# Contiguous stores and single strided loads of the x0 columns, an earlier gather order, and two reordered VectorE chunks in a DLRM tower with three CIN layers

### Which function is being tuned?

```python
e = jnp.stack([tbl_0[ids[:, 0]], ..., tbl_38[ids[:, 38]]], axis=1)      # (1024, 39, 16)

def cin_layer(X0, Xi, W, b):                                            # 128 outputs
    Wr = W.reshape(H, F0, Fi)
    return jnp.einsum('hjk,bjd,bkd->bhd', Wr, X0, Xi) + b[None, :, None]

Xi, res = e, []
for W, b in ((W0, b0), (W1, b1), (W2, b2)):
    Xi = cin_layer(e, Xi, W, b)
    res.append(Xi.sum(axis=2))
z = jnp.concatenate(res, axis=1)                                        # (1024, 384)
h = jnp.maximum(jnp.concatenate([z, dense_ctx], 1) @ W_top1 + b_top1, 0.0)   # 512
h = jnp.maximum(h @ W_top2 + b_top2, 0.0)                               # 256
y = h @ W_top3
```

### What was edited?

The gathered rows of a super-block from 2 on lie in another order: partition p, gather g now hold consecutive rows of the scratch tensor, so a partition's gathers are stored as one contiguous run. A store of a super-block is 2 DMAs instead of 3, and the second covers 80 partitions for the wrap-around rows. The loads of `x_left` and of the two parts of `prod` are one DMA each instead of three, with the rows of the 126-partition tiles ordered window first and copy second (the weights and the on-chip shift matrices follow). A new tile `x_rows`, loaded by one more DMA, feeds the transposes that read `x_left` before. In block 0, the 8 gathers of super-block 3 are issued as 5 ahead of the first fold and 3 after it, where they stood as 4, 2, 1 and 1 around four folds. SyncE issues the 8 DMAs of the first `x_diag` after the load of super-block 3 instead of before its store. VectorE takes chunks 2 and 4 of block 0 ahead of `x1_low(1)`, and `sum_x1(1)` after chunk 5.

```diff
--- before.py
+++ after.py
@@ -31,7 +31,7 @@
 WINDOWS = FP + 2
 K0 = R_TILE * WINDOWS
 EXT = WINDOWS + RS - 1
-EXTRA = EXT - FP
+EXTRA_PARTS = 80
 FIRST_TILES = [TILES, TILES, 3, 3, 3, 3, 3]
 
 
@@ -50,8 +50,8 @@
 
 
 SUPER_B = [BLOCK_B * n for n in SUPER_BLOCKS]
-FIELDS = [P // b for b in SUPER_B]
-GATHERS = [-(-FP // f) for f in FIELDS]
+GATHERS = [-(-FP * b // P) for b in SUPER_B]
+ROW_PARTS = [FP * b // g for b, g in zip(SUPER_B, GATHERS)]
 
 FIRST_ROWS = 5
 SHARED = 2
@@ -59,7 +59,7 @@
 BANDS = 5
 FIRST_GATHER = [FIRST_ROWS + sum(GATHERS[MADE:s]) for s in range(SUPERS + 1)]
 LATE_GATHERS = [8, 5, 4, 4, 3, 3, 3, 2]
-FIRST_LATE = [4, 2, 1, 1, 0]
+FIRST_LATE = [5, 3, 0, 0, 0]
 
 GC = F + 1
 BD_W = BLOCK_B * GC
@@ -143,7 +143,7 @@
     AX = mybir.AxisListType
 
 
-    cols_dram = [nc.dram_tensor(f"x0_columns{s}", (EXT * COLS[s] // D, D), f32)[:, :] for s in range(SUPERS)]
+    cols_dram = [nc.dram_tensor(f"x0_columns{s}", ((ROW_PARTS[s] + EXTRA_PARTS) * GATHERS[s], D), f32)[:, :] for s in range(SUPERS)]
 
     ctx = ExitStack()
     with ctx:
@@ -163,8 +163,8 @@
         b_cin, b_cin16 = sb("b_cin", [P, 2]), sb("b_cin16", [P, 2])
 
         bias_start, field_start = sb("bias_start", [P, H]), [sb(f"field_start{i}", [P, H]) for i in range(2)]
-        ident, shifted = sb("ident", [FP, 2, FP]), sb("shifted", [FP, TILES, R_TILE, WINDOWS])
-        thrice = sb("thrice", [FP, R_TILE, WINDOWS])
+        ident, shifted = sb("ident", [FP, 2, FP]), sb("shifted", [FP, TILES, WINDOWS, R_TILE])
+        thrice = sb("thrice", [FP, WINDOWS, R_TILE])
         bands, same_row = sb("bands", [P, BANDS, FP]), sb("same_row", [P, BLOCK_B, 1])
         row_of = sb("row_of", [P, P // BLOCK_B, BLOCK_B])
         emb_first, spread_rows = sb("emb_first", [P, FIRST_ROWS, D]), sb("spread_rows", [P, FIRST_ROWS, BLOCK_B, D])
@@ -173,6 +173,7 @@
         ids_sb, idx = sb("ids_sb", [P, 2, FIRST_GATHER[-1]], i32), sb("idx", [P, FIRST_GATHER[-1]], i32)
         emb = [sb(f"emb{s}", [P, GATHERS[s], D]) if s >= MADE else emb_first for s in range(SUPERS)]
         x_left = [sb(f"x_left{i}", [K0, MAX_COLS]) for i in range(2)]
+        x_rows = [sb(f"x_rows{i}", [FP, MAX_COLS]) for i in range(2)]
         prod = [sb(f"prod{i}", [K0, TILES * MAX_COLS]) for i in range(2)]
         x1_hi = [sb(f"x1_hi{i}", [P, MAX_COLS], f32r) for i in range(2)]
         x1_lo = [sb(f"x1_lo{i}", [P, MAX_COLS], f32r) for i in range(2)]
@@ -214,6 +215,7 @@
         gathered = [sem(f"gathered{s}") for s in range(SUPERS)]
         cols_stored = [sem(f"cols_stored{s}") for s in range(SUPERS)]
         left_loaded = [sem(f"left_loaded{s}") for s in range(SUPERS)]
+        x_rows_loaded = [sem(f"x_rows_loaded{s}") for s in range(SUPERS)]
         x_loaded = [sem(f"x_loaded{s}") for s in range(SUPERS)]
         x_rest_loaded = [sem(f"x_rest_loaded{s}") for s in range(SUPERS)]
         diag_loaded = [sem(f"diag_loaded{i}") for i in range(2)]
@@ -261,7 +263,7 @@
                 nc.vector.wait_ge(x_loaded[s], X_LOADED)
                 nc.vector.wait_ge(left_ready, s - MADE + 1)
             elif t == FIRST_TILES[s]:
-                nc.vector.wait_ge(x_rest_loaded[s], 16 * R_TILE)
+                nc.vector.wait_ge(x_rest_loaded[s], 16)
             n = COLS[s]
             nc.vector.tensor_tensor(tiles_of(s, t, 1), left_bank[0:K0, 0:n], tiles_of(s, t, 1),
                                     ALU.mult).then_inc(prod_ready, 1)
@@ -270,45 +272,42 @@
 
             engine.wait_ge(prod_ready, TILES * s + t + 1)
 
-        X_LOADED = 16 * R_TILE
+        X_LOADED = 16
         DIAG_LOADED = 16 * BLOCK_B
         TOP_LOADED = 16 * 7
-        STORES = {}
+        COLS_STORED = 16 * 2
 
         @block.sync
         def _(sp):
-            def store_fields(s, first, count, fields, row, semaphore):
-
-                parts, b = fields * SUPER_B[s], SUPER_B[s]
-                to = cols_dram[s][row * b:row * b + count * parts, :].rearrange("(g p) d -> p g d", p=parts)
-                sp.dma_start(to, emb[s][0:parts, first:first + count, :]).then_inc(semaphore, 16)
-                STORES[s] = STORES.get(s, 0) + 16
-
             def store_cols(s):
 
                 sp.wait_ge(gathered[s], 16 * GATHERS[s])
-                for row, n in ((0, FP), (FP, EXTRA)):
-                    whole, rest = divmod(n, FIELDS[s])
-                    store_fields(s, 0, whole, FIELDS[s], row, cols_stored[s])
-                    if rest:
-                        store_fields(s, whole, 1, rest, row + whole * FIELDS[s], cols_stored[s])
+                at = 0
+                for parts in (ROW_PARTS[s], EXTRA_PARTS):
+                    to = cols_dram[s][at:at + parts * GATHERS[s], :].rearrange("(p g) d -> p (g d)", g=GATHERS[s])
+                    sp.dma_start(to, emb[s][0:parts, :, :].rearrange("p g d -> p (g d)")).then_inc(cols_stored[s], 16)
+                    at += parts * GATHERS[s]
 
             def load_x(s):
 
 
-                sp.wait_ge(cols_stored[s], STORES[s])
+                sp.wait_ge(cols_stored[s], COLS_STORED)
                 sp.wait_ge(l0_done, TILES * (s - 1))
-                cols = cols_dram[s].rearrange("(f b) d -> f (b d)", b=SUPER_B[s])
-                (rs, _), (one, n) = cols.ap
-                for i in range(R_TILE):
-                    left = bass.AP(tensor=cols.tensor, offset=cols.offset, ap=[[rs, WINDOWS], [one, n]])
-                    sp.dma_start(x_left[s % 2][WINDOWS * i:WINDOWS * (i + 1), 0:n], left).then_inc(left_loaded[s], 16)
+                cols = cols_dram[s]
+                (_, _), (one, _) = cols.ap
+                rs, n = COLS[s] * one, COLS[s]
+                left = bass.AP(tensor=cols.tensor, offset=cols.offset, ap=[[rs, WINDOWS], [0, R_TILE], [one, n]])
+                sp.dma_start(x_left[s % 2][:, 0:n], left).then_inc(left_loaded[s], 16)
                 for t, count, loaded in ((0, FIRST_TILES[s], x_loaded[s]),
                                          (FIRST_TILES[s], TILES - FIRST_TILES[s], x_rest_loaded[s])):
-                    for i in range(R_TILE if count else 0):
-                        right = bass.AP(tensor=cols.tensor, offset=cols.offset + (TILES * i + t) * rs,
-                                        ap=[[rs, WINDOWS], [one, count * n]])
-                        sp.dma_start(tiles_of(s, t, count)[WINDOWS * i:WINDOWS * (i + 1), :], right).then_inc(loaded, 16)
+                    if count:
+                        right = bass.AP(tensor=cols.tensor, offset=cols.offset + t * rs,
+                                        ap=[[rs, WINDOWS], [TILES * rs, R_TILE], [one, count * n]])
+                        sp.dma_start(tiles_of(s, t, count), right).then_inc(loaded, 16)
+                if s - 2 >= MADE:
+                    sp.wait_ge(xs_ready, s - 1)
+                rows = bass.AP(tensor=cols.tensor, offset=cols.offset, ap=[[rs, FP], [one, n]])
+                sp.dma_start(x_rows[s % 2][:, 0:n], rows).then_inc(x_rows_loaded[s], 16)
 
             def load_diag(first, s):
 
@@ -342,9 +341,9 @@
 
             store_cols(2)
             load_x(2)
-            load_diag(0, MADE - 1)
             store_cols(3)
             load_x(3)
+            load_diag(0, MADE - 1)
             load_diag(2, 2)
             store_cols(4)
             load_x(4)
@@ -402,8 +401,7 @@
                     .then_inc(semaphore, 16)
 
             def gather(s, i):
-                parts = SUPER_B[s] * min(FIELDS[s], FP - i * FIELDS[s])
-                gather_rows(emb[s][0:parts, i, :], FIRST_GATHER[s] + i, gathered[s])
+                gather_rows(emb[s][0:ROW_PARTS[s], i, :], FIRST_GATHER[s] + i, gathered[s])
 
             for i in range(FIRST_ROWS):
                 gather_rows(emb_first[:, i, :], i, first_gathered[i])
@@ -496,7 +494,7 @@
 
             def copy_left(s):
 
-                act.wait_ge(left_loaded[s], 16 * R_TILE)
+                act.wait_ge(left_loaded[s], 16)
                 wait_product(act, s - 1, TILES - 1)
                 nc.scalar.copy(left_bank[0:K0, 0:COLS[s]], x_left[s % 2][:, 0:COLS[s]]).then_inc(left_ready, 1)
 
@@ -689,10 +687,10 @@
             dve.wait_ge(ident_made, 2)
             eyes = ident[:, :, :].rearrange("p a b -> p (a b)")
             (row, parts), (one, _) = eyes.ap
-            copies = bass.AP(tensor=eyes.tensor, offset=eyes.offset, ap=[[row, parts], [0, R_TILE], [one, WINDOWS]])
+            copies = bass.AP(tensor=eyes.tensor, offset=eyes.offset, ap=[[row, parts], [one, WINDOWS], [0, R_TILE]])
             nc.vector.tensor_copy(thrice[:, :, :], copies).then_inc(thrice_made, 1)
             shifts = bass.AP(tensor=eyes.tensor, offset=eyes.offset,
-                             ap=[[row, parts], [one, TILES], [TILES * one, R_TILE], [one, WINDOWS]])
+                             ap=[[row, parts], [one, TILES], [one, WINDOWS], [TILES * one, R_TILE]])
             nc.vector.tensor_copy(shifted[:, :, :, :], shifts).then_inc(shifted_made, 1)
             for par in range(2):
```

(22 more changed lines are left out.)

### What does the profiler show before the change?

One profiled execution on the slowest core, in us unless ns is written; L12 is line 12 of the kernel. 1 busy time (PEld: TensorE's weight loads), 2 busy tenths in 40 slices (PEclk: granted clock), 3 DMA queues, 4 the chain that ended last, 5 costly groups with the idle time before them and its releaser, 6 DMA issues.

```text
span 194.0 us, 3056 instructions; the slowest of 8 cores (189.8 to 194.0 us)
## 1 busy us (share of the span) xinstructions
PE 183.2 (94%) x824; PEld 140.8 (73%) x824; DVE 143.0 (74%) x454; ACT 100.6 (52%) x327; POOL 129.5 (67%) x137
## 2 busy tenths in 40 slices
PE   6989978899499999999999999999999999999995
PEld 2478957588267767778777777877786887888994
DVE  7243889968548489969599999799878899894000
ACT  2022548548224484548484645675465766763013
POOL 6783745989998588989888848467364768661000
PEclk9987699999759999999999999999999999999999
DMA  4398528225812671024930249239920000000000
GB/s 54 71 251 222 159 30 176 40 23 127 198 19 23 142 180 14 8 23 82 199 63 2 23 55 225 50 104 321 331 57 5 13 0 2 0 2 3 0 0 0
DMA packets 16875, 16.00 MB, mean 82 GB/s; under 512 B 12251, under 2 KB 14178, under 8 KB 16730
## 3 DMA queue, kind: packets, MB, share of 16 engines
q1 hardware_dynamic: 15514, 15.48, 34.1%
q0 software_dynamic: 1344, 0.33, 2.0%
HBM read 15.03 MB, written 0.44 MB: 80 GB/s over the span
## 4 chain that ended last, share of the span: by engine, by line
PE 72%; issue 7%; DMA 6%; ACT 5%; POOL 4%; SPq 2%; DVE 2%; another core or an unknown queue 1%; POOLq 0%
PE t_bank L798 45%; PE x_bank L777 12%; PE g_bank L817 5%; PE g_bank L934 4%; DMA prod<-x_columns 2%; ACT w_hi L479 2%; DMA prod<-w_b 2%; POOL fold L441 2%; PE t_bank L919 2%; ACT scaled L511 2%; POOL emb L400 2%; DMA emb<-table,idx 1%; DVE acc L639 1%; SPq L284 1%
## 5 line engine op out<-in xcount | busy, mean ns | idle before, releaser
L511 ACT ACTIVATE scaled<-t_bank,x_scale 128x128 f32<-128x128 f32 x256 | 73.1, 371 | 43.1 <-PE t_bank L798 41.8
L639 DVE SCALAR_TENSOR_TENSOR acc<-t_bank,x_scale,acc 128x128 f32<-128x128 f32 x320 | 88.6, 341 | 9.2 <-PE t_bank L798 7.5
L798 PE MATMUL t_bank<-w_hi,x_hi 128*128 128x512 f32 (+1 forms) x160 | 76.1, 476 | 1.7 <-ACT scaled L511 1.7
L798 PE MATMUL t_bank<-w_hi,x_lo 128*128 128x512 f32 (+1 forms) x160 | 63.2, 395 | 0.0
L798 PE MATMUL t_bank<-w_lo,x_hi 128*128 128x512 f32 (+1 forms) x160 | 62.9, 393 | 0.0
L441 POOL TENSOR_TENSOR fold<-fold,scaled 128x512 f32<-128x512 f32 x30 | 38.9, 1297 | 20.1 <-ACT scaled L511 19.1
L400 POOL DMA_INDIRECT emb<-table,idx x37 | 37.0, 999 | 10.1 <-issue 3.3
L798 PEld LDWEIGHTS t_bank<-w_hi,x_hi 128*128 128x128 f32 x160 | 30.7, 192 | 12.3 <-issue 3.2
L777 PE MATMUL x_bank<-prod,w_sum 126*128 126x384 f32 (+2 forms) x98 | 34.0, 465 | 4.3 <-DVE prod L266 3.5
L798 PEld LDWEIGHTS t_bank<-w_lo,x_hi 128*128 128x128 f32 x160 | 30.6, 191 | 9.5 <-issue 0.6
L798 PEld LDWEIGHTS t_bank<-w_hi,x_lo 128*128 128x128 f32 x160 | 30.5, 191 | 6.9 <-DVE x_lo L612 0.3
(11 more groups left out here) (87 smaller groups left out, 119.0 us busy)
## 6 DMA issues: line engine op xcount, KB each, us to landing
prod<-x_columns SPq DMA_DIRECT2D x12, 252.0 KB
w<-w_t SPq DMA_DIRECT2D x1, 2496.0 KB, 11.5
prod<-x_columns SPq DMA_DIRECT2D x12, 189.0 KB
g_all<-w_t SPq DMA_DIRECT2D x3, 512.0 KB, 4.5
top<-w_top SPq DMA_DIRECT2D x1, 768.0 KB, 12.6
x_left<-x_columns SPq DMA_DIRECT2D x12, 63.0 KB
g_all<-w_t SPq DMA_DIRECT2D x1, 704.0 KB
emb<-table,idx POOLq DMA_INDIRECT x37
```

The lines of the kernel that those rows point to most:

```text
L511: last = nc.scalar.activation(scaled[n % SCALED_BUFFERS][a][:, i * H:(i + 1) * H], t_bank[(CHUNKS * n + c) % T_BANKS][:, i * H:(i + 1) * H ...
L639: nc.vector.scalar_tensor_tensor(total, t_bank[(CHUNKS * n + c) % T_BANKS][:, x * H:(x + 1) * H], x_scale[:, n, j:j + 1], total if e >= CH ...
L798: last = nc.tensor.matmul(bank[:, 0:w], x[s % 2][:, cols], wt[:, fields], start=(i == 0), stop=(i == 2))
```

### What were the times without the change?

| quantity | value |
|---|---|
| time before, median of 3 | 195.15 us (195.04 to 196.17) |
| the profiled execution's own time | 195.78 us |
| its span, slowest core (core 5) | 194.0 us, mean granted TensorE clock 0.965 |
| fastest core (core 1) | 189.8 us, clock 1.000 |
| TensorE busy (core 5) | 183.2 us, 94% of the span |
| VectorE, GpSimd, ScalarE busy | 143.0, 129.5, 100.6 us |
| TensorE's longest wait on a line | L777, for `prod` by VectorE L266: 3.5 us in 2 waits, longest 2.5 |
| DMA packets | 16,875, of them 12,251 under 512 B |

### What did the forecast say?

TensorE, busy 94% of the span, was taken as the bound; 2.1 us of wait and about 3.0 of clock, with 0.3 perhaps lost elsewhere, made 5 us off 195.15: 190.2 us, 8 times in 10 within 188.2 to 192.9.

### Faster or slower?

Faster: a run takes 1.1% less time than it did.

The changed kernel took 192.74 us (median of 10), the kernel before 195.85 us in the same rounds; the ratio is 0.9889, 95% interval 0.985 to 0.9927. That is 1.1% faster, 2.2 us of 195.15, where 5 us were forecast. The two medians also hold executions in which one die was disturbed, while the ratio and its interval go by the others. In the profiled execution (192.4 us) the slowest core is core 3 with a span of 190.7 us, and the cores span 187.2 to 190.7 us.

The account below looks back on a forecast made before the run.

Parts of the forecast that it names:

- Gathers 3.7 us sooner, data ahead of need: Super-block 3's last gather comes about 3.7 us forward; data land near 45 us, before VectorE is free at 48.65.
- the fewer and larger DMAs: Super-block 3's stores and loads: fewer DMAs save about 0.5 us of issue in stores, about 1.5 in loads.
- 2.1 us of wait and 3.0 us of clock: Super-block 3: TensorE's 2.55 us wait shrinks to about 0.4; full clock over 51 to 58 us gains about 3.0.
- The work after 58 us stays: From 58 us to the end, where TensorE hardly waits: no change.
- The baseline and the slowest core: Whole kernel: 5 us, sized on one profile's stall, come off 195.15 us, giving 190.2 us.
- VectorE's two chunks, 0 to 0.3 us: Block 0: the reordered VectorE chunks add a gain of 0 to 0.3 us on the profiled core.
- The slower side: Every super-block: a single 126-row load lands 5 us later, TensorE waits and loses clock, about 198 us; slower overall 0.04.

Follow-up runs that it names:

- second pair of profiles: Both kernels, unaltered, run and profiled again on one chip: changed 193.37 us, before 195.62 us, ratio 0.9885 without an interval.

### Why was the prediction right about the stall and wrong about what it was worth?

**The main cause.** The kernel got 1.1% faster (ratio 0.9889, interval 0.985 to 0.9927) because the data of super-block 3 now land before VectorE asks for them. TensorE's wait there fell from 2.55 us (core 5, the slowest before) to 0.37 us (core 3, the slowest after), and the halved clock that followed the wait is gone, 1.00 instead of 0.53 in 51 to 58 us. With only the gather order and the place of the diagonal's DMAs changed, the kernel had the same 152.2 us from super-block 2 to the end as the changed kernel, against 155.8 us before. That the gain is 1.1% and not the 2.6% forecast has three reasons. The 5.0 us were read from one core of one long execution, and the mean core had 3.5 to 4.4 us of wait and lost clock to win; 0.9 us of it were given back later, where VectorE's sum is held up by GpSimd; and the 2.2 us by which the slowest core of an execution stands above the mean core stayed.

**Gathers 3.7 us sooner, data ahead of need: held.** The prediction put the last gather 3.7 us earlier. Counted from GpSimd's first fold it moved from 7.7 us (core 5 before) to 4.0 us (core 3 after), 3.7 us. In all eight cores of the changed kernel the first tile of super-block 3 follows that of super-block 2 after 11.6 to 12.0 us, where it took 13.6 to 15.8. The prediction ascribed this to gathers and DMAs together. The runs separate them: with the gather order alone changed, 152.8 us passed from super-block 2 to the end, with everything but the gather order 153.7, with the whole change 152.2, and 152.2 as well with the gather order and the diagonal's place alone. So the fewer and larger DMAs, for which the prediction counted 2.0 us of issue time, bought nothing once the gathers were early and the diagonal out of the way. The step that it passed over is the diagonal: with the gathers alone, two cores still waited 2.6 us, because SyncE was 5.2 us in the diagonal's DMAs when the rows had landed.

**2.1 us of wait and 3.0 us of clock: held for the core it was read from.** Core 5 before took 13.8 us from the first tile of super-block 2 to that of super-block 3, which holds the wait, and 11.6 us from there to the first `g_bank` matmul (the product with `x_diag`), which holds the low clock; the changed kernel takes 11.6 and 8.7: 2.2 and 2.9. But this was the core with the most clock to win; the mean over the cores was 2.8 us of wait and 1.6 us of clock, and 2.1 and 1.4 us in a second pair of profiles (four cores of the kernel before). So the term of 3.0 us of clock was mis-sized for the kernel as a whole: 1.4 to 1.6 us.

**"The work after 58 us stays": this step failed.** The prediction put the work behind the stall at no change without a reason. From the first `g_bank` matmul to the end it grew by 0.9 us in the mean, from 131.0 to 131.9 us. In two kernels with only part of the change, the five cores that kept the early wait had 130.9 to 131.0 us as before, and the eleven that lost it 131.6 to 132.3. VectorE's sum `x2` at the end of a super-block, with both operands in SBUF, is held while GpSimd folds, and already from 0.36 us into a gather that a fold follows. TensorE and VectorE now run 2.5 us earlier against GpSimd (on core 2, the first `g_bank` matmul of block 1 stood 1.8 us ahead of GpSimd's `acc` of block 3, and now 4.3), and the sum of block 4 falls into a gather with a fold right behind it, instead of late into a fold: on core 3 1.81 us instead of 0.79, and TensorE waits 1.07 us for it. (On one core of the changed kernel, and on six of eight in its second profile, it is the sum of block 1 instead, 1.5 to 1.9 us long. Not every long sum costs: that of block 5 took 2.0 us in the kernel before, and TensorE did not wait.) With the sum made earlier in the same block the stretch fell to 130.6 us, with one gather moved to a later block, and VectorE's program left alone, to 130.9. The Trainium skill, in the section "Who interferes with whom" of the page SBUF — State Buffer, says that "A DVE instruction with two SBUF inputs contends with a GpSimd instruction that reads SBUF", and that the ports they share are an exclusive lock, so that the one that comes second is blocked, not slowed. For the folds the trace agrees: the product of layer 0, with one operand in PSUM, keeps its 0.55 us beside them (core 3 at 58.67 us, inside the fold from 58.63 to 59.91 us), and a sum issued inside a fold lasts until that fold is over. For the gathers the measurement goes further: the sum that was issued at 94.73 us, 0.35 us ahead of the fold, was held through that fold all the same, though it came first.

**The baseline and the slowest core: this step failed too.** The prediction read 5 us off core 5 of one execution (195.78 us, its slowest core at 194.0), took them off the median of 195.15 us, and took for granted that this core's gain is the kernel's. Over 20 timed executions of the kernel before, in other rounds, the slowest core stands at 192.7 us in the mean: 1.3 us less than the core that was read. And the metric is the slowest of eight. How late a core reaches super-block 2 differs by 1.9 to 4.7 us within one profiled execution (2.4 us in that of the kernel before, 3.9 in that of the changed one), and over the timed executions the slowest core is 2.2 us above the mean core before and after alike. In the changed kernel the slowest core is the one that is last there: core 3, at 38.8 us, where core 5 was at 37.7 before. Its ScalarE shows two long waits on the way:

```profile
24.88 0.37 ACT L520 ACTIVATE field_start<-t_bank,x_scale 128x128 f32<-128x128 f32 x1 [1.79 <-remote]
25.15 1.36 ACT L477 CAST w_hi<-g_all 128x1408 fp32r<-128x1408 f32 x1
28.73 0.37 ACT L492 ACTIVATE x_hi<-x_bank,b_cin 128x128 fp32r<-128x128 f32 x1 [2.23 <-remote]
```

They are waits of 1.8 and 2.2 us for something that the profile can't name; behind the second TensorE waits 2.3 us for ScalarE. Such waits do not settle it, as the core that reached super-block 2 first of all, at 34.8 us, had one of 2.2 us too. The clock goes with it more closely: core 3's was 0.83 in its first 20 us. Of the 80 cores in the ten profiles, the 32 with a granted clock of 1.00 in both 0 to 20 and 20 to 36 us reached super-block 2 at 34.8 to 36.3 us, and the nine with 0.85 or less in one of the two at 36.7 to 40.2. In seven of the eight profiles of kernels with all or part of the change the slowest core is the one that reaches super-block 2 last.

**The sum, corrected.** On core 5 the forecast of 5.0 us comes to 194.0 less 5.0, 189.0 us of span. The slowest core of the changed kernel's profile has 38.8 + 11.6 + 8.7 + 131.6 = 190.7 us. Against core 5 before, that is 2.2 and 2.9 us won, 0.7 lost behind, 1.1 lost ahead. Against the average execution before (192.7), the average slowest core after (191.0, nine executions) is 1.7 us better, and the mean core 1.6 us (190.5 to 188.9). The second pair of profiles gives the mean core 3.5 us of wait and clock less 0.9, so 2.6 us; the 1 us between that and the timed 1.6 is not explained.

**VectorE's two chunks, 0 to 0.3 us: not distinguishable from nothing.** With the old order put back, super-block 2 started at 35.8 us in the mean instead of 36.2, and the time was no longer.

**The slower side** (a single load that spreads worse over the DMA engines and lands 5 us later) did not come. The single loads landed in time on all cores.

**What stays open.** What ScalarE waits for in the first 28 us, and what lowers the clock of some cores in the first 36 us, and so what makes the slowest core, is not settled; no run changed it. Nor is what decides whether the clock falls behind a wait: in the kernel before, cores that waited 3.0 us had 1.00, 0.86 and 0.79 over 51 to 58 us; with only the gather order changed, two cores waited 2.6 us and kept 1.00; with everything but the gather order, waits of 2.0 to 2.3 us left 0.76 to 0.87. Removing the 1.1 us of `x2` lowered the mean core by 1.1 to 1.3 us, but the time by only 0.1 to 0.3 us, in other rounds than the changed kernel's 192.74 and within the noise, so that its worth in time is not shown.

### What carries over to other kernels?

When a stall is removed, ask what the freed engine will meet: two engines that loop with the same period keep their offset, so a shift of 2 us can move one short instruction under another engine's long one in every execution. When a program's metric is the slowest of several cores, take the size of a gain from the mean of the cores and from several executions, and check which stretch makes the slowest core; a gain read from the worst core of one profile was an upper bound here. And where one sequencer issues all DMAs, an earlier release of one of them can be lost to what stands ahead of it in the program, as it was here on two cores of eight.

### What did the runs show of the hardware?

- VectorE's 128x128 sum of two SBUF operands took 0.28 us alone and up to 2.1 us beside GpSimd's gathers and folds. It was held through the rest of a gather and the fold behind it (issued at 94.73 us, gather to 95.06, fold from 95.08, done at 96.54), so it did not get in between the two. Issued in the first 0.34 us of a gather it took 0.28 us (15 of 15, in the ten profiles from 50 to 130 us), issued 0.36 us into it or later 1.5 to 2.1 us (103 of 103).
- After a wait of 2.55 us TensorE's granted clock was 0.53 over 7 us, mostly the 1.2 GHz level; after 0.37 us it stayed at 1.00, the 2.4 GHz level. Waits of 1.1 us later in the kernel left it at 1.00. A wait as long as 3.0 us also left it at 1.00 on core 1 of the profile before, and waits of 2.0 to 2.3 us with the old gather order in the changed kernel left 0.76 to 0.87, so the length alone does not decide.
- The stores of 64-byte runs (three DMAs) took 3.2 us from the first issue to the first load on core 5 before (2.8 us on core 2 with gathers and diagonal moved), the contiguous ones (two DMAs) 1.9 to 2.0 us on the eight cores of the changed kernel. DMA packets fell from 16,875 to 10,693. It mattered only while the gathers were late: with the old gather order the rest of the change took 2.0 us off the way from super-block 2 to the end, with the early gathers and the diagonal moved nothing.
